# Cross-attention and a mixture of experts in one kernel: the row transposes moved ahead of the attention transposes, and the query product given another PSUM bank

## The chip, the cores and the metric

The kernel runs on one core of one Trainium2 chip. The metric is the device time of one execution, in microseconds. TensorE, VectorE, ScalarE, GpSimd and SyncE are called PE, DVE, ACT, POOL and SP, as the profile does; PEld is PE's loading of weights.

## The reference

Four batches of 1,024 rows with 256 features each go through a layer norm and a cross-attention with 16 heads over 77 context rows, then through a layer norm, one shared expert and the two best of seven routed experts.

```python
def _L0_xattn_ref(x, context, context_mask, Wq, Wk, Wv, Wo):
    q = (x @ Wq).reshape(B, N, HEADS, hd).transpose(0, 2, 1, 3)
    k = (context @ Wk).reshape(B, M, HEADS, hd).transpose(0, 2, 1, 3)
    v = (context @ Wv).reshape(B, M, HEADS, hd).transpose(0, 2, 1, 3)
    scores = jnp.einsum('bhid,bhjd->bhij', q, k) * scale
    scores = jnp.where(context_mask[:, None, None, :], scores, max_neg)
    out = jnp.einsum('bhij,bhjd->bhid', jax.nn.softmax(scores, axis=-1), v)
    return out.transpose(0, 2, 1, 3).reshape(B, N, DIM) @ Wo

x = x + _L0_xattn_ref(_layernorm(x, axis=-1), ctx_768, mask_BxS2_bf1, Wq, Wk, Wv, Wo)
x = x + _L0_ffn_ref(_layernorm(x, axis=-1), ...)   # shared SwiGLU + top 2 of 7 routed SwiGLUs, width 1024
```

## The kernel before

Phase A is the attention, in 32 tiles of 128 rows; phase B is the experts, in blocks of 256 rows. The change touches phase A alone. The program is written by hand, engine by engine: every engine has its own instruction stream, runs it in order, and waits on semaphores with `wait_ge`.

Phase A is a software pipeline. In step i each engine works on several tiles at once: `has(o)` says whether tile i + o exists and `tile(o)` is its number. On PE one step is, in order:

- `score`: the raw scores of tile i + 1, from the query `qT`, in four row groups j = 0 to 3, each into its own PSUM bank `G0 + j` (L511). DVE takes the maximum of each bank (`maximum`, L954) and splits it into `top`.
- `score_T` and `subtract_top`: the transposed scores of tile i less the transposed maximum (`top_T`), into banks 4 to 7 (L519, L526). ACT makes the exponentials of them (`soften`, L740).
- `attend`: tile i - 1's exponentials times its values, into bank `G0` (L535). ACT copies it to `o_s`.
- In steps 8, 12, ..., 28 and 32 also `route_group` (L550), the router's logits of four tiles; in the step behind it one transpose more (L600). Both use the upper half of the bank of the attention transposes.
- The attention transposes: two transposes of `att` of tile i - 2, into bank `G0 + 1` (L554). DVE copies them to `attT` (semaphore `pe_ot`, L979).
- The row transposes: two of the normalised rows `xn` of tile i + 2, and two of the second norm's rows `xn2` of tile i - 4, into bank `G0 + 2` (L554 too, since a helper records them). One ACT copy takes all to `both_T` (semaphores `pe_rows` and `ac_rows`, L734).
- One transpose of `top` of tile i + 1, into the first quarter of bank `G0 + 3` (L614). ACT copies it to `top_T` (semaphore `ac_top`, L734; `top_T` lies in `hid_lo`, so the profile calls this copy `hid_lo<-ps`).
- Four transposes of `o_s` (L618), which DVE normalises to `att`.
- `query`: the query of tile i + 2 from `both_T`, eight products into bank `G0 + 3`, behind the quarter with the transposed maximum (L542). It waits for `ac_rows` and for `ac_top`. DVE copies it to `qT` (L1004), and the next step's `score` waits for that.
- The output product from `attT` (L644), tile i - 2. In the next step DVE adds it to the input rows (L969); `score_T` writes the bank that this addition reads and waits for it (`dv_x1`).

DVE's order in a step is: the addition (L969), the four maxima (L954) and `top`, the copy to `attT`, the norm statistics of the rows that come in (L945, L948), reciprocal and normalisation of the attention (L991, L993), the statistics of the second norm (L945, L948), the copy to `qT`. In a step with `route_group` a copy (L975) stands ahead of `attT`, in the step behind it one of the logits (L977).

ACT's order is: normalise `xn`, normalise `xn2`, two `soften`, the copy to `o_s`, the copy to `both_T`, the copy to `top_T`, two `soften`.

Steps -2 to 3 fill the pipeline (some operations are missing, and the values of batches 0 to 3 are projected in steps -2 to 2, L498). In the text below, a plain step is one of the 14 from 4 to 29 with neither addition, a group step is one of the six with `route_group` (8, 12, ..., 28), and a logits step is one of the six behind them (9, 13, ..., 29). Steps 30 to 35 drain it; between the last ones the first products of phase B stand (L686).

Of the kernel before, what the change touches and what calls it, by code (L numbers as in the profile page):

```python
# [26 lines left out]
P = 128  # L27
B, N, D = 4, 1024, 256
# [24 lines left out]
GROUP = 4  # L53
# [17 lines left out]
def cut(o, n):  # L71
    return slice(o, o + n)
# [8 lines left out]
def program(nc, x, ctx_w, mask, mask_t, experts, consts, token_no, pads, out):  # L81
# [5 lines left out]
    with ExitStack() as stack:  # L87
# [6 lines left out]
        def sems(name, n):  # L94
# [5 lines left out]
        ident_s, wq_f, wo_f, wr_f, head_s, valsel_f, upper_f, expert_f = (  # L100
            consts_s[:, cut(e - n, n)] for e, n in zip(ends, CONST_COLS))
        wq_s, wo_s, wr_s, expert_s = (a.rearrange("p (k n) -> p k n", k=2) for a in (wq_f, wo_f, wr_f, expert_f))
# [37 lines left out]
        att = sb("att", [P, D])  # L140
        probT = (probT_0, sb("probT_1", [P, RG, 4 * P]))
        both_T = sb("both_T", [P, 1 + GROUP, KT * P])
        xnT = both_T[:, 0, :].rearrange("p (k n) -> p k n", k=KT)
# [40 lines left out]
        qT = sb("qT", [P, 2, KT * P])  # L184
# [5 lines left out]
        ps = stack.enter_context(nc.psum_tensor("ps", [P, 8, 512], F32))  # L190
        G0, S0 = 0, RG
# [4 lines left out]
        logits_T = routes[:, cut(KEY_COLS, P)]  # L196
# [21 lines left out]
        pe_rows, pe_qp, pe_ot, pe_wo, pe_r = (sem(n) for n in ("pe_rows", "pe_qp", "pe_ot", "pe_wo", "pe_r"))  # L218
        pe_s, pe_top, pe_st, pe_o, pe_back = (sem(n) for n in ("pe_s", "pe_top", "pe_st", "pe_o", "pe_back"))
        ac_rows, ac_o, ac_top, ac_exp = (sem(n) for n in ("ac_rows", "ac_o", "ac_top", "ac_exp"))  # L220
        dv_max, dv_hi, dv_top, dv_ont, dv_qt = (sem(n) for n in ("dv_max", "dv_hi", "dv_top", "dv_ont", "dv_qt"))
        dv_rc, dv_norm, dv_x1, dv_l, dv_wide, dv_rt, dv_lg = (sem(n) for n in ("dv_rc", "dv_norm", "dv_x1", "dv_l", "dv_wide", "dv_rt", "dv_lg"))
# [71 lines left out]
        def grouped(i):  # L294


            return i % GROUP == 0 and 2 * GROUP <= i <= TILES

        def banks(i):

            return (S0 + 3, G0, S0 + 2) if i > TILES else (G0 + 1, G0 + 2, S0)
# [181 lines left out]
        def _(pe):  # L485
            mm = nc.tensor.matmul
# [20 lines left out]
            def score(batch, slot):  # L507

                for half in range(KT):
                    for j in range(RG):  # L510
                        i = mm(ps[:, G0 + j, cut(half * 2 * M, 2 * M)], qT[row_group(j), slot, cut(half * P, P)],  # L511
                               keys[row_group(j), batch, half, :], start=True, stop=True)
                i.then_inc(pe_s, 1)
# [25 lines left out]
            def query():  # L539
                for half in range(KT):  # L540
                    for k in range(KT):
                        i = mm(ps[:, G0 + 3, cut(P + half * P, P)], wq_s[:, k, cut(half * P, P)], xnT[:, k, :],  # L542
                               start=k == 0, stop=k == KT - 1)
                i.then_inc(pe_qp, 1)

# [6 lines left out]
            def transpose_rows(dst, src):  # L552
                for k in range(KT):
                    i = nc.tensor.transpose(dst[:, cut(k * P, P)], src[:, cut(k * P, P)], ident_s)  # L554
                return i

            def step(s, has, tile, batch):
                if has(1):
                    pe.wait_ge(dv_qt, tile(1) + 1)
                    if tile(1) == 0:  # L560
                        pe.wait_ge(dv_keys, 1)
                    if has(-2):
                        pe.wait_ge(dv_norm, tile(-2) + 1)
                    if has(-3):
                        pe.wait_ge(dv_ont, tile(-3) + 1)
                    score(batch(1), (s + 1) % 2)
                if has(0):
                    if tile(0) < B:
                        pe.wait_ge(dv_vals, tile(0) + 1)
                    if tile(0) == 0:  # L570
                        pe.wait_ge(dv_minus, 1)
                    if has(-1):
                        pe.wait_ge(ac_exp, 4 * tile(-1) + 4)
                    if has(-3):
                        pe.wait_ge(dv_x1, tile(-3) + 1)
                    score_T(batch(0), s % 2)
                    pe.wait_ge(ac_top, tile(0) + 1)
                    subtract_top()
                if has(-1):
                    if has(1):  # L580
                        pe.wait_ge(dv_max, 4 * tile(1) + 1)
                    elif has(-2):
                        pe.wait_ge(dv_norm, tile(-2) + 1)
                    if not has(0):
                        pe.wait_ge(ac_exp, 4 * tile(-1) + 4)
                    attend(batch(-1), (s + 1) % 2)
                if has(-2):
                    pe.wait_ge(dv_norm, tile(-2) + 1)
                    if has(1):
                        pe.wait_ge(dv_max, 4 * tile(1) + 2)  # L590
                    elif has(-3):
                        pe.wait_ge(dv_ont, tile(-3) + 1)
                    if grouped(tile(0)):
                        pe.wait_ge(ac_rows, tile(0) + 2)
                        if tile(0) == 2 * GROUP:
                            pe.wait_ge(dv_wide, 1)
                        route_group()
                    if grouped(tile(-1)):
                        pe.wait_ge(dv_rt, tile(-1) // GROUP - 1)
                        nc.tensor.transpose(ps[:, banks(tile(0))[0], cut(D, P)], logits_T, ident_s)  # L600
                    transpose_rows(ps[:, banks(tile(0))[0], 0:D], att[:]).then_inc(pe_ot, 1)
                if has(2) or has(-LX):
                    if has(1):
                        pe.wait_ge(dv_max, 4 * tile(1) + 3)
                    if has(2):
                        pe.wait_ge(ac_xn, tile(2) + 1)
                        i = transpose_rows(ps[:, banks(tile(0))[1], 0:D], xn[:, s % 2, :])
                    if has(-LX):
                        pe.wait_ge(ac_xn2, tile(-LX) + 1)
                        i = transpose_rows(ps[:, banks(tile(0))[1], D:2 * D], xn2[:, s % 2, :])  # L610
                    i.then_inc(pe_rows, 1)
                if has(1):
                    pe.wait_ge(dv_top, tile(1) + 1)
                    nc.tensor.transpose(ps[:, G0 + 3, 0:P], top[:].rearrange("p j n -> p (j n)").bitcast(F32), ident_s).then_inc(pe_top, 1)  # L614
                if has(-1):
                    pe.wait_ge(ac_o, tile(-1) + 1)
                    for n in range(4):
                        i = nc.tensor.transpose(ps[:, G0, cut(n * P, P)], o_s[:, n, :], ident_s)  # L618
                    i.then_inc(pe_back, 1)
                if has(-LX) and tile(-LX) >= GROUPED:  # L620
                    pe.wait_ge(ac_rows, tile(0) + 3)
                    if tile(-LX) > GROUPED:
                        pe.wait_ge(dv_l, tile(-LX) - GROUPED)
                    for k in range(KT):
                        last = mm(ps[:, S0 + 1, 0:E], xn2T[:, s % GROUP, k, :], wr_s[:, k, :], start=k == 0, stop=k == KT - 1)
                    last.then_inc(pe_r, 1)
                if has(2):
                    pe.wait_ge(ac_rows, tile(2) + 1)
                    if has(1):
                        pe.wait_ge(ac_top, tile(1) + 1)  # L630
                    query()
                    if tile(2) == 0:
                        pe.wait_ge(ld_values, 16)
                        project_values(0)
                if has(-2):
                    pe.wait_ge(dv_ont, tile(-2) + 1)
                    if tile(-2) == 0:
                        pe.wait_ge(ld_const, 32)
                    if has(0):
                        pe.wait_ge(ac_exp, 4 * tile(0) + 1)  # L640
                    elif has(-3):
                        pe.wait_ge(dv_x1, tile(-3) + 1)
                    for k in range(KT):
                        last = mm(ps[:, banks(tile(0))[2], 0:D], attT[:, k, :], wo_s[:, k, :], start=k == 0, stop=k == KT - 1)  # L644
                    last.then_inc(pe_wo, 1)
                if has(1) and 0 < tile(1) < B:
                    pe.wait_ge(ac_exp, 4 * tile(0) + 3)
                    project_values(tile(1))
# [229 lines left out]
        def _(dv):  # L878
# [82 lines left out]
            def step(s, has, tile):  # L961
# [39 lines left out]
                    key_values()  # L1001
                if has(2):
                    dv.wait_ge(pe_qp, tile(2) + 1)
                    V.tensor_copy(qT[:, s % 2, :], ps[:, G0 + 3, cut(P, D)]).then_inc(dv_qt, 1)  # L1004
                if has(2) and tile(2) == 0:
                    lay_values(0)
                if has(1) and 0 < tile(1) < B:
# [223 lines left out]
```

## Time and profile before

| | |
|---|---|
| median of 3 runs | 1210.6 us (1208.03 to 1211.51) |
| the profiled execution | 1206.39 us, its span 1204.6 us |
| PE busy | 1149.9 us (95%) |
| DVE busy | 586.6 us (49%) |
| ACT busy | 457.1 us (38%) |
| POOL busy | 359.3 us (30%) |
| mean granted clock of TensorE | 0.993 |
| phase A, to the last draining step | about the first 263 us of the span |

The busy shares are means over the two phases. The change lies within the first fifth of the span, so its stretch has to be read by itself. The ends of matmuls are modelled: where one matmul seems to start before its forerunner has ended, the difference of two starts is the pace.

### The profile page before, as it was taken

What the parts mean: (1) busy time and instruction counts of PE and PEld (TensorE: products, weight loads), DVE (VectorE), ACT (ScalarE), POOL (GpSimd) and SP (SyncE); (2) the same over time, 40 slices, a digit from 0 to 9 for tenths busy, and PEclk for the clock granted to TensorE, in tenths of its full rate; (3) what the DMA queues carried; (4) which work ended last, traced back from release to release, by engine and by line L of the source; (5) the groups of instructions that cost most, each with busy time, mean ns of one, the idle gap of its engine ahead of it and who ended that gap; (6) DMA issues with size and microseconds to landing.
All of it is one profiled execution on the core that took longest, in us unless ns stands there. A gap on an engine that the chain in (4) does not pass through costs nothing.

```text
span 1204.6 us, 29979 instructions
## 1 busy us (share of the span) xinstructions
PE 1149.9 (95%) x11602; PEld 1104.6 (92%) x11603; DVE 586.6 (49%) x1285; ACT 457.1 (38%) x810; POOL 359.3 (30%) x473
## 2 busy tenths in 40 slices
PE   5999999979999999999999999999999999999995
PEld 3778778779999999998999999999999999999995
DVE  4667677637533333354346354543346346343342
ACT  1566666654332233243225243432233234223221
POOL 1244344320477200003223323133223223223222
PEclk9999999999999999999999999999999999999998
DMA  5133333242422111114212433322124121112111
GB/s 207 47 95 98 99 94 98 78 151 91 150 54 53 40 39 52 52 27 145 28 29 36 132 79 88 109 48 32 21 34 135 23 34 31 26 31 35 22 31 18
DMA packets 66729, 81.00 MB, mean 67 GB/s; under 512 B 18136, under 2 KB 60632, under 8 KB 65624
## 3 DMA queue, kind: packets, MB, share of 16 engines
q1 hardware_dynamic: 48976, 41.13, 11.6%
q0 software_dynamic: 16160, 19.22, 9.9%
q10 hardware_dynamic: 1528, 19.75, 4.2%
q8 instruction: 45, 0.74, 0.3%
q14 instruction: 20, 0.16, 0.1%
HBM read 53.26 MB, written 27.03 MB: 67 GB/s over the span
## 4 chain that ended last, share of the span: by engine, by line
PE 90%; issue 3%; DMA 2%; ACT 2%; DVE 1%; POOL 1%; POOLq 0%; ACTq 0%; DVEq 0%
PE ps L686 48%; PE ps L672 24%; PE ps L542 3%; PE ps L519 3%; PE ps L535 2%; PE ps L644 2%; PE ps L554 2%; PE ps L511 2%; PE ps L658 1%; DMA out_rows<-arena,rows_s 1%; PE ps L526 1%; ACT hid_lo L734 1%; DMA routes<-in_ctx_w 1%; ACT both_T L734 0%; PE ps L492 0%
## 5 line engine op out<-in xcount | busy, mean ns | idle before, releaser
L686 PE MATMUL ps<-xT_hi,w_hi 128*128 128x256 f32 x1664 | 472.1, 284 | 2.8 <-DVE arena L1040 2.8
L686 PE MATMUL ps<-xT_hi,w_lo 128*128 128x256 f32 x1664 | 471.6, 283 | 0.0
L686 PE MATMUL ps<-xT_lo,w_hi 128*128 128x256 f32 x1664 | 471.6, 283 | 0.0
L803 ACT ACTIVATE arena<-ps 128x512 f32<-128x512 f32 x208 | 124.5, 598 | 534.8 <-PE ps L686 534.8
L686 PEld LDWEIGHTS ps<-xT_hi,w_hi 128*128 128x128 f32 x1664 | 320.2, 192 | 3.2 <-issue 2.2
L686 PEld LDWEIGHTS ps<-xT_hi,w_lo 128*128 128x128 f32 x1664 | 320.2, 192 | 0.0
L686 PEld LDWEIGHTS ps<-xT_lo,w_hi 128*128 128x128 f32 x1664 | 320.1, 192 | 0.1
L1040 DVE TENSOR_TENSOR arena<-arena,ps 128x512 f32<-128x512 f32 x208 | 142.8, 687 | 329.6 <-PE ps L686 326.0
L452 POOL DMA_INDIRECT out_rows<-arena,rows_s x74 | 119.4, 1614 | 433.0 <-DVE rows_s L1063 388.4
L672 PE MATMUL ps<-w_hi,hid_hi 128*128 128x256 f32 x832 | 239.2, 287 | 0.2 <-issue 0.2
L672 PE MATMUL ps<-w_lo,hid_hi 128*128 128x256 f32 x832 | 235.9, 284 | 0.0
L672 PE MATMUL ps<-w_hi,hid_lo 128*128 128x256 f32 x832 | 235.9, 283 | 0.0
L672 PEld LDWEIGHTS ps<-w_hi,hid_hi 128*128 128x128 f32 x832 | 160.2, 193 | 0.6 <-issue 0.6
L672 PEld LDWEIGHTS ps<-w_hi,hid_lo 128*128 128x128 f32 x832 | 160.2, 193 | 0.0
L672 PEld LDWEIGHTS ps<-w_lo,hid_hi 128*128 128x128 f32 x832 | 160.0, 192 | 0.0
L734 ACT ACTIVATE hid_hi<-arena 128x512 fp32r<-128x512 f32 x208 | 130.4, 627 | 59.4 <-DVE arena L1040 59.4
L1034 DVE TENSOR_TENSOR hid_lo<-arena,hid_hi 128x512 fp32r<-128x512 f32 x208 | 142.7, 686 | 5.3
L466 POOL DMA_INDIRECT arena<-xn_d,slots_g x72 | 75.3, 1046 | 172.3 <-DMA slots_g<-table_d 139.3
L442 POOL DMA_INDIRECT table_d<-pay,pos x64 | 66.2, 1035 | 72.4 <-DVE routes L1140 53.2
L1062 DVE TENSOR_SCALAR arena<-ps,slots_m 128x256 f32<-128x256 f32 x72 | 31.5, 479 | 108.3 <-PE ps L672 99.4
L954 DVE TENSOR_REDUCE smax<-ps 128x4 f32<-128x308 f32 x128 | 52.3, 470 | 9.3 <-PE ps L511 9.3
L404 POOL TENSOR_SCALAR mv<-mv 128x1 f32<-128x1 f32 x64 | 14.5, 227 | 140.7 <-DVE mv L948 138.4
(145 smaller groups left out, 1082.2 us busy)
## 6 DMA issues: line engine op xcount, KB each, us to landing
raw<-in_experts ACTq DMA_DIRECT2D x6, 3072.0 KB, 10.5
arena<-in_x SPq DMA_DIRECT2D x64, 128.0 KB, 3.5
raw<-in_experts SPq DMA_DIRECT2D x2, 3072.0 KB, 10.1
x_d<-x SPq DMA_DIRECT2D x32, 128.0 KB, 3.7
xn_d<-xn SPq DMA_DIRECT2D x32, 128.0 KB, 3.2
xT_d<-both_T SPq DMA_DIRECT2D x32, 128.0 KB, 2.1
arena<-xT_d SPq DMA_DIRECT2D x16, 256.0 KB
arena<-x_d SPq DMA_DIRECT2D x16, 256.0 KB, 2.9
```

Source lines behind the costliest of these rows:

```text
L442: po.indirect_dma_start(out=table_d, out_offset=bass.IndirectOffsetOnAxis(ap=pos[:, k, t:t + 1], axis=0), in_=pay[:, k, t, :], in_offset=N ...
L452: po.indirect_dma_start(out=out, out_offset=bass.IndirectOffsetOnAxis(ap=rows_s[:, t:t + 1], axis=0), in_=y[:, t, :], in_offset=None, comp ...
L466: po.indirect_dma_start(out=xin[:, t, :], out_offset=None, in_=xn2_d, in_offset=bass.IndirectOffsetOnAxis(ap=slots_g[:, t, 0:1], axis=0)). ...
L519: mm(ps[0:M, S0 + j, cut(q * P, P)], keys[row_group(j), batch, q // 2, cut(q % 2 * M, M)], qT[row_group(j), slot, cut(q // 2 * P, P)], sta ...
L542: i = mm(ps[:, G0 + 3, cut(P + half * P, P)], wq_s[:, k, cut(half * P, P)], xnT[:, k, :], start=k == 0, stop=k == KT - 1)
L672: i = mm(ps[:, Y_BANK + t, 0:D], a[:, f, cut(t * P, P)], w[par][:, cut(o, D)], start=f == 0 and n == 0, stop=f == FT - 1 and n == 2)
L686: i = mm(ps[:, bank, cut(f * BLK, BLK)], w[par][:, cut(o, P)], a[:, k, :], start=k == 0 and n == 0, stop=k == KT - 1 and n == 2)
L734: return nc.scalar.activation(dst, src, ACT.Copy)
L803: nc.scalar.activation(gate[:, p % 2, :], ps[:, GATE + p % 2, :], ACT.Silu).then_inc(b_silu[p], 1)
L954: V.tensor_reduce(smax[:, j, :], ps[:, G0 + j, 0:4 * M].rearrange("p (q k) -> p q k", k=M), AX.X, ALU.max).then_inc(dv_max, 1)
L1034: V.tensor_tensor(hid_lo[:, pair, :], hid[:, pair, :], hid_hi[:, pair, :].bitcast(F32), ALU.subtract).then_inc(b_hlo[p], 1)
L1040: V.tensor_tensor(hid[:, cut(2 * p, 2), :].rearrange("p f n -> p (f n)"), gate[:, p % 2, :], ps[:, UP + p % 2, :], ALU.mult).then_inc(b_h[ ...
```

## The change

PE's order: the row transposes and their waits now stand directly behind `attend` (and `route_group`); the attention transposes follow them, and the transposed logits with them. The query goes into columns 0 to 255 of bank `G0 + 2`, the bank of the third score group and of the row transposes, no longer into bank `G0 + 3` beside the transposed maximum. Its wait for `ac_top` is gone; `score`, which overwrites bank `G0 + 3`, has it now. DVE's copy to `qT` reads the other bank. No operation is added or taken away.

```diff
@@ query
-                        i = mm(ps[:, G0 + 3, cut(P + half * P, P)], wq_s[:, k, cut(half * P, P)], xnT[:, k, :],
+                        i = mm(ps[:, G0 + 2, cut(half * P, P)], wq_s[:, k, cut(half * P, P)], xnT[:, k, :],
@@ PE's step, ahead of score
                         pe.wait_ge(dv_ont, tile(-3) + 1)
+                    if has(0):
+                        pe.wait_ge(ac_top, tile(0) + 1)
                     score(batch(1), (s + 1) % 2)
@@ PE's step, behind attend
                         route_group()
-                    if grouped(tile(-1)):
-                        pe.wait_ge(dv_rt, tile(-1) // GROUP - 1)
-                        nc.tensor.transpose(ps[:, banks(tile(0))[0], cut(D, P)], logits_T, ident_s)
-                    transpose_rows(ps[:, banks(tile(0))[0], 0:D], att[:]).then_inc(pe_ot, 1)
                 if has(2) or has(-LX):
                     if has(1):
                         pe.wait_ge(dv_max, 4 * tile(1) + 3)
...
                     i.then_inc(pe_rows, 1)
+                if has(-2):
+                    pe.wait_ge(dv_norm, tile(-2) + 1)
+                    if grouped(tile(-1)):
+                        pe.wait_ge(dv_rt, tile(-1) // GROUP - 1)
+                        nc.tensor.transpose(ps[:, banks(tile(0))[0], cut(D, P)], logits_T, ident_s)
+                    transpose_rows(ps[:, banks(tile(0))[0], 0:D], att[:]).then_inc(pe_ot, 1)
@@ PE's step, ahead of query
                     pe.wait_ge(ac_rows, tile(2) + 1)
-                    if has(1):
-                        pe.wait_ge(ac_top, tile(1) + 1)
                     query()
@@ DVE's step
                     dv.wait_ge(pe_qp, tile(2) + 1)
-                    V.tensor_copy(qT[:, s % 2, :], ps[:, G0 + 3, cut(P, D)]).then_inc(dv_qt, 1)
+                    V.tensor_copy(qT[:, s % 2, :], ps[:, G0 + 2, 0:D]).then_inc(dv_qt, 1)
```

## Rows read from the trace of the kernel before

**Rows 1.** A stretch of the span: length, busy time of each engine (instructions), clock, DMA.
```profile
55.00:236.20 181.20, 171.13 (x3199) 143.78 (x3198) 127.58 (x400) 118.43 (x234) 77.35 (x207) 1.00 0.32 94
```
**Rows 2.** Waits (us, times, longest), 55 to 236.2 us; last row 0 to 400.
```profile
PE ps L542 <- ACT hid_lo L734: 10.1, 26, 0.4
PEld ps L511 <- DVE qT L1004: 9.0, 27, 0.3
...
PE ps L542 <- ACT hid_lo L734: 11.5, 28, 0.9
```
**Rows 3.** Timeline of PE, steps 11 and 12: start us, us, what.
```profile
106.52 0.44 PE L554 MATMUL ps<-consts_s,att 128*128 128x128 f32 x2
...
107.01 0.38 PE L554 MATMUL ps<-consts_s,xn 128*128 128x128 f32 x2
...
108.34 1.13 PE L542 MATMUL ps<-both_T,consts_s 128*128 128x128 f32 x8 [0.38 <-ACT hid_lo L734]
109.30 1.03 PE L644 MATMUL ps<-consts_s,attT 128*128 128x256 f32 x4
110.26 0.81 PE L511 MATMUL ps<-keys,qT 32*128 32x154 f32 x16
```
**Rows 4.** Timeline of ACT, step 11: o_s, both_T and top_T copies.
```profile
106.65 0.60 ACT L734 ACTIVATE arena<-ps 128x512 f32<-128x512 f32 x1
107.43 0.60 ACT L734 ACTIVATE both_T<-ps 128x512 f32<-128x512 f32 x1 [0.18 <-PE ps L554]
107.92 0.27 ACT L734 ACTIVATE hid_lo<-ps 128x128 fp32r<-128x128 f32 x1
```
**Rows 5.** Timeline of DVE, step 11, and the addition of step 12.
```profile
106.99 0.42 DVE L979 COPY attT<-ps 128x256 f32<-128x256 f32 x1 [0.65 <-PE ps L554]
...
109.50 0.42 DVE L1004 COPY qT<-ps 128x256 f32<-128x256 f32 x1
110.47 0.42 DVE L969 TENSOR_TENSOR x<-ps,arena 128x256 f32<-128x256 f32 x1 [0.54 <-PE ps L644]
```
**Rows 6.** Timeline of DVE, step 12, a group step.
```profile
114.48 0.41 DVE L979 COPY attT<-ps 128x256 f32<-128x256 f32 x1
...
115.39 0.18 DVE L948 BATCH_NORM_AGGREGATE mv<-stat 128x2 f32<-128x6 f32 x1 [0.16 <-DVE stat L945]
115.49 0.22 DVE L991 RECIPROCAL rsum<-ps 128x16 f32<-128x16 f32 x1
...
116.65 0.18 DVE L948 BATCH_NORM_AGGREGATE mv<-stat 128x2 f32<-128x6 f32 x1 [0.15 <-DVE stat L945]
116.79 0.42 DVE L1004 COPY qT<-ps 128x256 f32<-128x256 f32 x1
```
**Rows 7.** Timeline of PE, the score of step 13.
```profile
117.54 0.81 PE L511 MATMUL ps<-keys,qT 32*128 32x154 f32 x16
```
**Rows 8.** Timeline of DVE and PE, step 25 (logits), score of 26.
```profile
205.10 0.41 DVE L979 COPY attT<-ps 128x256 f32<-128x256 f32 x1
...
207.51 0.42 DVE L1004 COPY qT<-ps 128x256 f32<-128x256 f32 x1
...
208.27 0.81 PE L511 MATMUL ps<-keys,qT 32*128 32x154 f32 x16
```
**Rows 9.** Timeline where PE idles until DVE: steps -1 and 0, step 31.
```profile
26.51 0.42 DVE L1004 COPY qT<-ps 128x256 f32<-128x256 f32 x1 [2.40 <-PE ps L542]
26.99 1.03 PEld L511 LDWEIGHTS ps<-keys,qT 32*128 32x128 f32 x16 [0.81 <-DVE qT L1004]
...
242.18 0.42 DVE L969 TENSOR_TENSOR x<-ps,arena 128x256 f32<-128x256 f32 x1
...
242.72 0.91 PEld L519 LDWEIGHTS ps<-qT,keys 32*77 32x77 f32 x32 [1.52 <-issue]
```
**Rows 10.** Timeline of step 33, in the drain.
```profile
256.34 0.38 ACT L734 ACTIVATE both_T<-ps 128x256 f32<-128x256 f32 x1 [1.19 <-PE ps L554]
...
257.25 1.11 PE L644 MATMUL ps<-consts_s,attT 128*128 128x256 f32 x4
```

## The prediction

> **What bounds the kernel now.** I read the stretches first: from step 4 to step 29 phase A takes 181.2 us, and PE is busy for 171.1 of them at a granted clock of 1.00 [rows 1]. So PE all but fills phase A, and ten microseconds are open there. Phase B, the rest of the span, keeps its instructions and is left out of the sum. Then the waits: PE's idle time in this stretch is one wait, 26 times, 10.1 us in total, that of the query (L542) for ACT's copy of the transposed maximum [rows 2]. The change aims at it: the idle 0.38 us ahead of each query. The same view has PEld waiting 27 times for DVE's `qT`, 9.0 us, and PE itself not at all. That second wait is the one to watch: it ends when PE is ready anyway, but it shows who is next.
>
> Last I read the timeline of one step, engine by engine, for slack. The query starts at 108.34, the output product 0.96 behind it, and the score 0.96 behind that, at 110.26, with no idle time in front of either [rows 3]. That is PE's own pace (eight products of 0.12, four of 0.24), so the score is held by PE. On DVE the `qT` copy runs from 109.50 to 109.92, and the next score starts at 110.26 [rows 3, 5], 0.34 later. Where PE is truly idle until `qT`, the copy ends at 26.93 and the weights of the score load at 26.99 [rows 9]: 0.06 is the latency. So `qT` has 0.34 - 0.06 = 0.28 us to spare.
>
> **What the change gains at the query.** Of the three pairs of transposes behind `attend` the first runs from 106.52 to 106.96 and the last from 107.01 to 107.39; the middle one ends about halfway, at 107.17 [rows 3]. With the row pairs first, `pe_rows` comes at 107.17 in place of 107.39. ACT's `both_T` copy started 0.04 behind its pair, at 107.43, after 0.18 of idle time [rows 4]; it can start at 107.25 at the latest, since ACT is free then, and ends 0.60 later, at 107.85. The query needs nothing else. It may start at about 107.9 to 108.0, where PE has just finished its other transposes (it was idle for 0.38 before 108.34, so from 107.96). All of the 0.38 us goes. Taken alone: 26 x 0.38 = 10 us, and 11.5 with the two early steps that wait too [rows 2].
>
> **What the change costs at DVE.** The attention pair moves from the first place to the third: it ends at 107.39 in place of 106.96, so `pe_ot` and the copy to `attT` come 0.43 us later. Nothing on PE needs `attT` soon (the output product starts over 1.5 us later), but DVE runs in order, and behind this copy are queued the statistics of the incoming rows, the reciprocal, the normalisation, the second statistics, and the `qT` copy. From `attT` to the last of the statistics it takes 116.65 - 114.48 = 2.17 us, and the instruction behind such a row starts 115.49 - 115.39 = 0.10 later: 2.27 us from `attT` to the earliest `qT`, with DVE never idle but for its own link waits [rows 6]. In a logits step the transposed logits stay directly ahead of the attention pair, and in a group step the router's products stay ahead of both, so the shift is 0.43 in every step.
>
> The slack against it, by kind of step, is what `qT` waits now beyond 2.27 us, and the 0.28 behind it:
> - plain: 109.50 - 106.99 - 2.27 = 0.24, plus 0.28: 0.52 [rows 5, 3]. The score comes 0.43 - 0.52 = -0.09 us, earlier.
> - group: 116.79 - 114.48 - 2.27 = 0.04, plus 117.54 - 117.21 - 0.06 = 0.27: 0.31 [rows 6, 7]. The score comes 0.12 us later.
> - logits: 207.51 - 205.10 - 2.27 = 0.14, plus 208.27 - 207.93 - 0.06 = 0.28: 0.42 [rows 8]. The score comes 0.01 us later.
>
> From the score to the attention pair PE is dense and stays so, so these differences are those of the period: the loop that bounds a step is then PE from score to attention pair, and DVE from `attT` to `qT`. 14 x -0.09 + 6 x 0.12 + 6 x 0.01 = -0.5 us. PE still idles for some 0.3 us a step, but ahead of the score.
>
> **Small terms.** `score_T` waits for DVE's addition. In step 12 that ends at 110.89, 0.63 behind the score's start [rows 5], and in step 31 the load of `score_T` follows the addition's end, 242.60, by 0.12 [rows 9]; so it may hold `score_T` now, by a few hundredths, since the score's own products take about that long. With the score held by `qT`, the addition runs right behind the copy, ends 0.3 us sooner against the score, and no longer holds it. I put this between 0 and 0.05 a step and take 0.02: -0.5 us. Two early steps waited 11.5 - 10.1 = 1.4 us for `top_T` [rows 2], and DVE has room there. Of this between 0.3 (0.16 each, what `top_T` ends behind `both_T` [rows 4]) and 1.4 goes; nearer to the lower end, since `both_T` holds the query next: -0.4 us. In the drain, step 33 has no query: `both_T` started at 256.34 behind the last pair, and the logits and the output product at 257.25 hang on it [rows 10]; with the row pair in front of the attention pair it starts about 0.3 us earlier (a pair and a single transpose, by the pace of 0.12 each), and `attT` (0.2 later) just keeps up: -0.3 us. In step 32 the row pair waits for its normalised rows, and the attention pair now stands behind it, but so do the transposes of `o_s`, which bound that step already: 0.
>
> The moved waits: the rows need the third maximum and `xn2`, and PE idles ahead of no transpose now [rows 3], nor would it at a start 0.2 to 0.5 us earlier, since both are made while PE is at `score_T` and `attend`; `score`'s new wait for `ac_top` is for a copy that ended over two microseconds earlier (108.19 against 110.26 [rows 3, 4]). The queues of SP and POOL: the store of the transposed rows is released 0.2 us earlier, the two small chains of POOL 0.43 us later, and with them `xn2`, which ACT makes ahead of `soften` and PE wants only behind `attend`. DVE's `top` is finished before the transposes in either order. I cost all of that at nothing; were `xn2` late, the row pair would stall the attention pair behind it by the same amount, at most the 0.43 us a step.
>
> One price is not in the rows. `score` has a fourth semaphore to wait for. The single wait ahead of the score cost 0.06, the wait ahead of `score_T`, which has two semaphores, 0.12 [rows 9]. So a further wait costs between 0 and 0.06; the wait for `qT` is still the first of the list and the others are long fulfilled, so I take 0, and 26 x 0.06 = 1.6 us as the other end. The Trainium skill (Perfetto Trace Analysis, Identifying Dependency Chains) says that instructions that wait on several engines may get extra semaphore instructions in front of them. By that the moved wait isn't free but is put on just the instruction that now bounds the step. The two latencies agree with such a cost; whether this wait pays it no row here can show. By the page the sum would be near zero, and it stays within no change.
>
> **Sum.** -0.5 - 0.5 - 0.4 - 0.3 = -1.7 us. Against the profiled execution, 1206.39 us, that is 1204.7. This execution lies 4.2 us under the median of the runs, 1210.6, so the prediction is 1210.6 - 1.7 = 1208.9 us. A measurement of this kernel tells some 0.3% (3.6 us) from no change; so this is "no change".
>
> **The rivals.**
> - The whole gain. If DVE's order didn't bind, the score would follow PE at its pace and all of the 11.5 us would go: 1199.1 us. For it speaks that DVE is busy only 127.6 of 181.2 us in this stretch [rows 1]. Against it: the idle time lies ahead of `attT` and behind `qT`, not between them. Partly true, if the 2.27 us shrink when PE is never late (a reciprocal whose input is long ready, say): each 0.1 us a step is 2.6 us. Chance of more than 3.6 us less: 0.13.
> - Slower. The place is the score's wait for `qT`. If the 0.34 us between the two are a real latency and not slack (PEld is reported waiting for `qT` 27 times [rows 2]), only 0.24, 0.04 and 0.14 us stand against the 0.43, and the steps grow by 0.19, 0.39 and 0.29: 14 x 0.19 + 6 x 0.39 + 6 x 0.29 = 6.7 us, with the gains at both ends 6.0: 1216.6 us. It is slower than now once the latency is over about 0.12 us, and by a measurable 0.3% from some 0.26. Against it is the one free measurement, 0.06 [rows 9]. Chance: 0.11.
> - Nothing moves at the query, because `both_T` and not `top_T` had held it. `both_T` ended at 108.03 and the copy of the maximum at 108.19, and the query followed at 108.34 [rows 3, 4]; so 0.16 at the least is freed by the wait alone and the rest by the order. Even then DVE's chain sets the score, and the time is the forecast's.
>
> **How the numbers follow.** The forecast (with the third rival and the fourth wait's price, which end in the same place) has 0.76, the whole or partial gain 0.13, the slower one 0.11. These are the chances of same, faster and slower. Range: the forecast's own bounds are -3 us (0.05 more for each step) and +1.6 us (the fourth wait), with 1.5 us for what medians of such runs differ by: 1204.5 to 1212. To hold 8 in 10 with the part of the slower rival whose latency is only somewhat over 0.06, the upper end is 1213.5; the whole gain and the whole slip stay out.
>
> **What the profile after would show.** PE's wait for ACT ahead of L542 is gone or under 0.1 us. In its place PE's own idle time ahead of L511 is some 0.3 us, with DVE's `qT` as releaser, 26 times. DVE's idle time ahead of `attT` grows from 0.65 to about 1.1, that ahead of the addition (0.54 [rows 5]) goes, and `qT` starts 2.27 us behind `attT` in every kind of step. Score to score is 0.1 us shorter than now in plain steps, 0.1 longer than the 7.28 (110.26 to 117.54) in group steps [rows 3, 7], the same in logits steps. The stretch of 26 steps is 180.2 to 180.9 us in place of 181.2. The prediction is wrong if the waits ahead of L542 and L511 both vanish (the whole gain), or if the gap from `qT` to the score stays 0.3 us (slower).

## The result, and the profile after

The changed kernel takes 1202.05 us (median of 5 runs, 1198.24 to 1202.6), the kernel before 1210.6 us (5 runs, 1208.03 to 1211.51). The ratio is 0.993, with a 95% interval of 0.9915 to 0.9944: 0.7% faster, clear of no change, and below the range of the prediction (1204.5 to 1213.5). In a second comparison, on another chip, it was 1200.39 against 1206.56 us, ratio 0.9945 (0.9932 to 0.9957). So the change is worth between six and nine microseconds, where 1.7 were forecast. Every ratio below is against the kernel before in the same comparison.

What the profiles show of it lies in phase A. The stretches of the profile after, from the score of step 4 to that of step 30, and then phase B (length, busy time of PE, PEld, DVE, ACT, POOL, clock, DMA):

```profile
54.74:229.44 174.70, 165.39 (x3196) 142.76 (x3196) 122.37 (x400) 117.09 (x234) 76.74 (x206) 1.00 0.33 97
258.96:1200.30 941.34, 917.22 (x7587) 914.83 (x7587) 416.66 (x748) 306.27 (x511) 263.03 (x210) 0.99 0.25 57
```

The 26 steps take 174.7 us in place of 181.2 [rows 1], 6.5 less, where the forecast had 0.3 to 1.0. The drain behind them, up to the first long row of phase B's products, takes 29.52 us in place of 29.85 (-0.33; forecast -0.3), and the score of step 4 starts at 54.74 in place of 54.99. So phase B starts 7.1 us earlier, at 258.96 in place of 266.04. In the profiles of this study phase B lasts between 938.6 us (the one of before) and 941.3 us (the one after), and it differs by 1.9 us between two profiles of one kernel (941.3 and 939.4 us of the changed one); that is why the two profiled executions are only 4.3 us apart (1206.39 and 1202.05). Of the 8.55 us between the medians 7.1 are those of phase A; the rest is not explained by any row.

Waits in that stretch of the changed kernel (waiter, releaser, us, times, longest). Its line numbers from L614 on are a few higher than before: L646 is the output product, L971 the addition, L981 the `attT` copy, L1006 the `qT` copy:

```profile
PEld ps L511 <- DVE qT L1006: 20.3, 27, 1.2
DVE smax L956 <- PE ps L511: 15.3, 26, 0.6
DVE attT L981 <- PE ps L554: 12.3, 14, 0.9
PE ps L511 <- DVE qT L1006: 9.5, 26, 0.8
```

The 10.1 us ahead of L542 [rows 2] are gone, and PE now waits for `qT` instead, 26 times, 9.5 us. As forecast, the idle time wasn't removed but went from the query to the score. Yet the steps became much shorter. PE in steps 11 and 12 after:

```profile
104.77 0.38 PE L554 MATMUL ps<-consts_s,att 128*128 128x128 f32 x2
...
105.63 1.16 PE L542 MATMUL ps<-both_T,consts_s 128*128 128x128 f32 x8
106.62 1.03 PE L646 MATMUL ps<-consts_s,attT 128*128 128x256 f32 x4
107.92 0.81 PE L511 MATMUL ps<-keys,qT 32*128 32x154 f32 x16 [0.27 <-DVE qT L1006]
108.55 1.05 PE L519 MATMUL ps<-qT,keys 32*77 32x128 f32 x32
...
109.80 1.08 PE L535 MATMUL ps<-probT,vals 77*32 77x128 f32 x32
```

and DVE in the same steps:

```profile
105.19 0.42 DVE L981 COPY attT<-ps 128x256 f32<-128x256 f32 x1 [0.87 <-PE ps L554]
...
107.48 0.39 DVE L1006 COPY qT<-ps 128x256 f32<-128x256 f32 x1
107.79 0.42 DVE L971 TENSOR_TENSOR x<-ps,arena 128x256 f32<-128x256 f32 x1
108.80 1.63 DVE L956 TENSOR_REDUCE smax<-ps 128x4 f32<-128x308 f32 x4 [0.59 <-PE ps L511]
```

DVE does what was forecast: 2.29 us from `attT` to `qT`, and the score 0.05 behind the end of `qT` (107.87). DVE's idle time ahead of `attT` is 0.87 where about 1.1 was forecast: the loop of PE in between has become 0.2 shorter. What was not forecast stands in the other half of the loop. `score_T` starts 0.63 us behind the score. In the kernel before it was 0.78, and `attend` came 1.31 behind that, not 1.25 (PE of before, step 12, whose score is at 110.26 [rows 3]):

```profile
111.04 1.06 PE L519 MATMUL ps<-qT,keys 32*77 32x128 f32 x29
...
112.35 1.08 PE L535 MATMUL ps<-probT,vals 77*32 77x128 f32 x32
```

Median length of a step, score to score:

| | plain (14) | group (6) | logits (6) | 26 steps |
|---|---|---|---|---|
| before | 6.84 | 7.28 | 6.95 | 181.2 |
| forecast | 6.73 | 7.38 | 6.94 | 180.2 to 180.9 |
| after | 6.53 | 7.17 | 6.73 | 174.7 |

The forecast is too high by the same 0.20 or 0.21 us in every kind of step. 26 x 0.2 = 5.2 us is nearly all of the 5.5 us by which the stretch was missed (174.7 against 180.2).

### The profile page after: what moved, and what is told of

Same layout as the page of the kernel before. It is cut to its first block, busy times and chain, and to the rows that moved or that the text cites. A ratio compares the mean times of both kernels' runs of the same rounds, so it can differ in the third digit from the quotient of the medians.

```text
span 1200.3 us, 29985 instructions
## 1 busy us (share of the span) xinstructions
PE 1146.8 (96%) x11602; PEld 1106.7 (92%) x11603; DVE 581.1 (48%) x1285; ACT 455.1 (38%) x810; POOL 361.0 (30%) x473
## 3 DMA queue, kind: packets, MB, share of 16 engines
q0 software_dynamic: 16160, 19.22, 10.1%
## 4 chain that ended last, share of the span: by engine, by line
PE 86%; DVE 6%; issue 3%; DMA 2%; ACT 1%; POOL 0%; POOLq 0%; ACTq 0%; DVEq 0%
PE ps L688 48%; PE ps L674 24%; PE ps L535 2%; PE ps L519 2%; PE ps L511 2%; PE ps L554 2%; DVE stat L947 2%; PE ps L660 1%; DVE att L995 1%; DVE qT L1006 1%; PE ps L526 1%; PE ps L542 1%; DMA out_rows<-arena,rows_s 1%; DVE mv L950 1%; DMA routes<-in_ctx_w 1%
## 6 DMA issues: line engine op xcount, KB each, us to landing
raw<-in_experts SPq DMA_DIRECT2D x2, 3072.0 KB, 10.1
```

## The experiments

Theory 1: before the change `score_T` was held in every step by DVE's addition, which follows the output product, and the trace doesn't show it as idle time of PE. The change makes `qT` hold the score, the addition then runs while PE waits, and `score_T` comes at PE's own pace. Theory 2: the query's new bank makes products or copies faster by itself. Theory 3: DVE's chain from `attT` to `qT` isn't what bounds a step after the change.

One row of the kernel before speaks for theory 1 ahead of any run, that of the weight loads. PEld, step 12 before, and the same load after (each row holds the first of its 32 loads):

```profile
111.01 0.58 PEld L519 LDWEIGHTS ps<-qT,keys 32*77 32x77 f32 x20 [0.17 <-issue]
```

```profile
108.42 0.71 PEld L519 LDWEIGHTS ps<-qT,keys 32*77 32x77 f32 x22
```

Before, PEld stood idle for 0.17 us ahead of `score_T`, which the profile puts down to "issue" and not to DVE; in the stretch of the 26 steps that happens 25 times, 4.3 us in total. After the change it is gone, and the load follows the score's start by 0.50 in place of 0.75.

**The new bank alone** (order of the transposes as before):

```diff
-    i = mm(ps[:, G0 + 3, cut(P + half * P, P)], ...)     # query
+    i = mm(ps[:, G0 + 2, cut(half * P, P)], ...)
-    pe.wait_ge(ac_top, tile(1) + 1)                      # ahead of query; now ahead of score
-    V.tensor_copy(qT[:, s % 2, :], ps[:, G0 + 3, cut(P, D)])
+    V.tensor_copy(qT[:, s % 2, :], ps[:, G0 + 2, 0:D])
```

> The query's new bank and its moved wait alone, PE's order as before. Baseline rows: plain step 6.84 us, the query at 108.34, ACT's both_T done at 108.03. All theories: the query starts about 0.05 behind both_T, at 108.1, 0.23 earlier. DVE's chain is not shifted (earliest qT 109.26, so the score could start from 109.75), PE's pace puts the score at 110.03, so PE, not DVE, holds it. Theory 1 (DVE's addition holds score_T whenever PE holds the score): the addition keeps its distance of 0.78 from the score, because it still follows the output product; plain steps 6.61, the 26 steps 175.2 us instead of 181.2, in all about -6.3 us. Theory 2 (the new bank itself makes the products or copies faster): the score-to-score_T distance shrinks to 0.63 here too, plain steps 6.4, -11 us.

Measured: 1199.95 us, ratio 0.9942 (0.9928 to 0.9955); plain 6.61, group 7.05, logits 6.72, the 26 steps 175.2 us. PE of this kernel, steps 11 and 12:

```profile
104.50 1.16 PE L542 MATMUL ps<-both_T,consts_s 128*128 128x128 f32 x8
105.49 1.03 PE L644 MATMUL ps<-consts_s,attT 128*128 128x256 f32 x4
106.45 0.81 PE L511 MATMUL ps<-keys,qT 32*128 32x154 f32 x16
107.23 1.06 PE L519 MATMUL ps<-qT,keys 32*77 32x128 f32 x29
```

and DVE's addition:

```profile
106.66 0.42 DVE L969 TENSOR_TENSOR x<-ps,arena 128x256 f32<-128x256 f32 x1 [0.54 <-PE ps L644]
```

A plain step is 0.23 shorter, PE holds the score, and the distance to `score_T` is still 0.78, with the same bank as in the changed kernel. Theory 2 falls, theory 1 fits to the hundredth. The smaller part of the edit gives nearly as much as the whole of it: 6.0 of the 6.5 us in the 26 steps.

**The order alone** (query in the old bank, with its old wait):

```diff
+    i = mm(ps[:, G0 + 3, cut(P + half * P, P)], ...)     # query, as before
+    pe.wait_ge(ac_top, tile(1) + 1)                      # ahead of query, as before
```

> The order alone: row transposes first, attention transposes behind them, but the query stays in the fourth bank and waits for the copy of the transposed maximum. Theory 1: the query starts about 0.15 to 0.25 later than with both parts, but DVE's chain from attT sets qT and the score, and the addition runs right behind qT, so steps are as with both parts: 6.53 plain, 7.17 group, 174.7 us for the 26 steps, within 1 us of the changed kernel. Theory 2: the bank is what made the steps faster than forecast, so here they are as forecast, 6.73 plain, 180 us for the 26 steps, some 5 us slower than the changed kernel.

Measured: 1202.9 us, ratio 0.9962 (0.9949 to 0.9975); plain 6.63, group 7.26, logits 6.73, the 26 steps 176.2 us: 1.5 us more than with both parts. That is a little outside my "within 1 us", and the rows say why. DVE of this kernel:

```profile
107.25 0.39 DVE L1006 COPY qT<-ps 128x256 f32<-128x256 f32 x1
107.78 0.42 DVE L971 TENSOR_TENSOR x<-ps,arena 128x256 f32<-128x256 f32 x1
108.57 1.64 DVE L956 TENSOR_REDUCE smax<-ps 128x4 f32<-128x308 f32 x4 [0.36 <-PE ps L511]
```

and PE:

```profile
105.66 1.13 PE L542 MATMUL ps<-both_T,consts_s 128*128 128x128 f32 x8 [0.16 <-ACT hid_lo L736]
106.62 1.03 PE L646 MATMUL ps<-consts_s,attT 128*128 128x256 f32 x4
107.69 0.81 PE L511 MATMUL ps<-keys,qT 32*128 32x154 f32 x16
108.36 1.06 PE L519 MATMUL ps<-qT,keys 32*77 32x128 f32 x29
```

The query waits 0.16 for the transposed maximum, and its output product starts at 106.62, as in the changed kernel, but its `qT` copy runs 0.23 earlier (107.25 in place of 107.48), and the score with it. The addition follows the output product, 1.16 behind its start, and not the copy (0.53 behind `qT`'s start, where it is 0.31 in the changed kernel). So it is late against the score, and `score_T` is held a little, 0.67 behind the score. The addition explains this row, and with it the 1.5 us: `score_T` is held at 0.66 to 0.69 at the head of most plain and group steps, and they are 0.1 longer than in the changed kernel; at the head of the logits steps it starts at 0.63 or 0.64, and these are 6.73 in both. The comparison of these two runs also gave the changed kernel again, on their chip:

> The changed kernel once more, on the chip of these runs. Every theory: the same 26 steps of 174.7 us. What differs from its first profile is phase B's part of the span (941.3 us there, 938.6 in the profile of before), and shows how much of a difference of medians isn't phase A's.

Measured: 1200.39 us, the 26 steps 174.72 us, phase B 939.4 us. The 26 steps repeat to a few hundredths: 181.22 for a second profile of the kernel before, too (its expectation and its one time stand at the end of this section). The other parts need not. In this second profile of the changed kernel phase B is 1.9 us shorter than in the first. The start is 1.4 us shorter (step 4 at 53.35): PE's granted clock is back at 1.00 (2.4 GHz) from 0.50 (1.2 GHz) at 29 us, where that took until 34 us in the first profile. And the drain takes 31.09 us in place of 29.52, with a mean granted clock of 0.56 from 243.6 to 247.4 us (1.2 GHz for most of it), where the first profile has 1.00; in both PE had done the same products before, behind an idle time of 1.56 and 1.57 us.

**DVE's addition made later.** One or two reductions, whose result nobody reads, ahead of the addition of the changed kernel:

```diff
+    V.tensor_reduce(scratch[:, 60:61], wo_f[:, 0:D], AX.X, ALU.max)
     dv.wait_ge(pe_wo, n)
     V.tensor_tensor(x1[:, (s + 1) % 2, :], ps[...], xr[...], ALU.add)
```

> The changed kernel with one more reduction on DVE (256 elements to one, about 0.33 us, its result unused) directly ahead of the addition. In the changed kernel the addition ended at 108.21 and score_T could have loaded at 108.33, where it loaded at 108.55: 0.22 to spare. Theory 1 (score_T waits for the addition as soon as that is late): the addition ends 0.33 later, score_T starts 0.75 to 0.78 behind the score in place of 0.63, and the pace from score_T to attend goes back from 1.25 to 1.30: plain steps 6.65 to 6.70 (6.53 now), the 26 steps +3 to +4.5 us. If score_T's earlier start had another cause: no change, since DVE is idle for 0.59 behind the addition.

> The same with two such reductions (0.66 us). Theory 1: each further microsecond of the addition is now a microsecond of the step: score_T 1.08 to 1.11 behind the score, plain steps 6.97 to 7.03, the 26 steps +12 to +13 us. Another cause: less than +2 us.

Measured (one run each): 1204.99 and 1215.31 us; plain steps 6.71 and 7.04, the 26 steps 179.5 and 187.5 us, +4.8 and +12.8. The first is a little over the +3 to +4.5 expected, the second as expected. PE with one reduction:

```profile
108.95 0.81 PE L511 MATMUL ps<-keys,qT 32*128 32x154 f32 x16 [0.27 <-DVE qT L1007]
109.70 1.06 PE L519 MATMUL ps<-qT,keys 32*77 32x128 f32 x29
```

PE with two:

```profile
103.97 0.81 PE L511 MATMUL ps<-keys,qT 32*128 32x154 f32 x16 [0.28 <-DVE qT L1008]
105.04 1.06 PE L519 MATMUL ps<-qT,keys 32*77 32x128 f32 x29 [0.27 <-DVE x L973]
```

With one, `score_T` is back at 0.75, and PE shows no idle time at all ahead of it. With two it is at 1.07, and only 0.27 of the 0.44 us lost is called idle. The `score` row is 0.81 long by its modelled end, the pace of its products is 0.63, and a wait of up to 0.18 behind it is hidden. In both runs the load of `score_T` follows the addition's end by 0.12, as in the kernel before.

**The addition made earlier, in the kernel before.** The output product goes out in two column halves in two banks (one bank from step 32 on), and DVE adds a half as soon as it is there (not shown: two waits of PE that the halves bring, one more for the addition, in the drain, and one for a later exponential of ACT):

```diff
-    for k in range(KT):
-        last = mm(ps[:, banks(tile(0))[2], 0:D], attT[:, k, :], wo_s[:, k, :], ...)
-    last.then_inc(pe_wo, 1)
+    for h in range(2):
+        for k in range(KT):
+            last = mm(wo_out(tile(0), h), attT[:, k, :], wo_s[:, k, cut(h * P, P)], ...)
+        last.then_inc(pe_wo, 1)
...
+    dv.wait_ge(pe_wo, 2 * n - (tile(0) - 1 < TILES))     # 2n - 1, or 2n from one bank
+    V.tensor_tensor(x1[..., 0:P], wo_out(tile(0) - 1, 0), xr[..., 0:P], ALU.add)
+    dv.wait_ge(pe_wo, 2 * n)
+    V.tensor_tensor(x1[..., P:D], wo_out(tile(0) - 1, 1), xr[..., P:D], ALU.add).then_inc(dv_x1, 1)
```

> The kernel before, and only the addition's wait treated: the output product is made in two column halves in two banks, each half with its own semaphore step, and DVE adds each half when it is there. PE's work keeps its pace (eight products of 0.12 for four of 0.24), and the last half's addition takes some 0.29 in place of 0.42, so score_T would be free 0.05 before PE comes to it. Theory 1: score_T starts 0.63 behind the score in place of 0.78 and attend 1.25 behind that in place of 1.30, in steps that the change to transposes and banks doesn't touch: plain steps 6.64 in place of 6.84, the 26 steps 176.0 in place of 181.2. The wait of the query for the transposed maximum stays at 0.38. If the floor of 0.73 of the forecast is right: 6.80, at most -1.3 us.

Measured: 1201.98 us, ratio 0.9951 (0.9936 to 0.9965); plain 6.66, group 7.10, logits 6.77, the 26 steps 176.5 us. PE:

```profile
101.28 0.81 PE L515 MATMUL ps<-keys,qT 32*128 32x154 f32 x16
101.91 1.05 PE L523 MATMUL ps<-qT,keys 32*77 32x128 f32 x32
...
103.16 1.08 PE L539 MATMUL ps<-arena,vals 77*32 77x128 f32 x32
```

and DVE:

```profile
101.04 0.29 DVE L976 TENSOR_TENSOR x<-ps,arena 128x128 f32<-128x128 f32 x1
101.39 0.29 DVE L978 TENSOR_TENSOR x<-ps,arena 128x128 f32<-128x128 f32 x1
```

The distances are 0.63 and 1.25, those of the changed kernel, without either of its parts. This is the missing 0.2 us (0.18 in each kind of step), by itself, in the kernel before.

**The statistics of the incoming rows early**, on the changed kernel, moved from behind `attT` to behind the maxima, where DVE was idle:

```diff
     maximum(tile(1) + 1)
+    norm_stats(xa[:, (s + 3) % UNROLL, :], stat1[...], mv1[...], dv_bn1, dv_ag1, n)   # with its waits
 ...
     V.tensor_copy(attT[...], ps[...]).then_inc(dv_ont, 1)
-    norm_stats(xa[:, (s + 3) % UNROLL, :], stat1[...], mv1[...], dv_bn1, dv_ag1, n)
```

> The changed kernel with DVE's statistics of the incoming rows (0.92 us) moved ahead of the copy to attT, into DVE's idle 0.87 us. If DVE's chain from attT to qT is what bounds a step after the change, qT comes 0.46 to 0.5 us earlier (it is then held by the query's end, 0.31 less than now at the earliest by PE), and the score is PE's again: its wait of 0.27 (plain) to 0.47 (group) goes, plain steps 6.2 to 6.3, the 26 steps about 167 us, -7 to -8 us against the changed kernel. If instead the score's wait is latency or the addition's wait comes back (0.78 in place of 0.63 between score and score_T), only half of it or less: 6.4, -3 us.

Measured: 1193.82 us, ratio 0.9897 (0.9882 to 0.9911); plain 6.39, group 6.84, logits 6.41, the 26 steps 169.0 us, 5.7 less than the changed kernel. The plain step is that of the second of the two outcomes that I had named (6.4), the gain lies between the two (-3 and -7 to -8): DVE's chain was the bound (theory 3 falls), and once it is shorter PE holds the score in most steps and the addition is back. PE:

```profile
104.59 0.81 PE L511 MATMUL ps<-keys,qT 32*128 32x154 f32 x16
105.37 1.06 PE L519 MATMUL ps<-qT,keys 32*77 32x128 f32 x29
```

and DVE:

```profile
104.80 0.42 DVE L971 TENSOR_TENSOR x<-ps,arena 128x256 f32<-128x256 f32 x1 [0.33 <-PE ps L646]
```

The distance is 0.78 again; the addition waits for the output product.

**Both remedies** on the changed kernel:

> Both remedies on the changed kernel: the statistics of the incoming rows early (e6) and the output product and addition in halves. In e6 PE had no wait left but score_T's, 0.78 behind the score. Theory 1: it goes to 0.63 and 1.25, plain steps 6.20 in place of 6.40, the 26 steps 162 to 163 us in place of 167.6, about 5 us under e6, some 18 us under the kernel before. PE is then dense in a plain step. If DVE becomes the bound (one instruction more a step), 6.3.

Measured: 1190.23 us (1188.67 to 1190.75), ratio 0.9846 (0.9832 to 0.986); plain 6.21, group 6.65, logits 6.21, the 26 steps 164.2 us, and no wait of PE in any of them after step 4. This is the fastest of all kernels here, 1.5% under the one before. The plain steps are as forecast; the sum of 162 to 163 was too low by a slip. It started from 167.6 us for the kernel with the early statistics, whose 26 steps measured 169.0; from there the gain is 4.8, and about 5 was forecast.

**Where a remedy does nothing.** The same two edits on kernels of which theory 1 says whether they can help:

> The changed kernel with the output product and the addition in halves. There qT holds the score, and the addition was already off the path. So the halves give nothing: plain 6.53, group 7.17, the 26 steps 174.5 us, within 1 us of the changed kernel. If the addition still held score_T somewhere: 172 or less.

Measured: 1200.18 us, ratio 0.9927 (0.9904 to 0.9951); plain 6.53, group 7.17, logits 6.73, the 26 steps 174.3 us. Nothing. The waits of PE in its 26 steps:

```profile
PE ps L515 <- DVE qT L1015: 8.3, 25, 0.5
```

> The query's bank alone (e1) with the output product and the addition in halves. In e1 the score and score_T are PE's and the addition's: so the halves give their 0.2 a step: plain 6.41, group 6.85, logits 6.53, the 26 steps 170 us, 5 us under e1 and under the changed kernel, though the order of the transposes is the old one.

Measured: 1195.91 us, ratio 0.9894 (0.9874 to 0.9913); plain 6.43, group 6.87, logits 6.54, the 26 steps 170.5 us, and no wait of PE. The halves give 4.7 us with the old order of the transposes and 0.4 with the new one. So with the addition out of the way the order part of the change costs 3.8 us (174.3 against 170.5).

> The kernel before with the incoming statistics early, as in e6. There qT had 0.52, 0.31 and 0.42 us to spare and PE was held by the wait for the transposed maximum. If that is right: nothing, 26 steps of 181 us, within 1 us. If DVE's chain had already been part of the bound: 2 us or more less.

Measured (one run): the 26 steps 181.22 us, as before. The time, 1210.82 us, is higher, and two parts of that can be read: phase B took 940.4 us, and step 4 starts 2.5 us later, at 57.50. That delay is one of the clock: it is at 0.50 (1.2 GHz) from 22 to 39 us, and the `score_T` row of step 1 is 1.93 us long, where it is 1.11 in the kernel before. Steps 0 and 1, up to the score at 43.34, are 3.4 us longer than before, and those behind them are not.

> The kernel before, profiled once more. Every theory: the same 26 steps of 181.2 us. It shows what phase B and the drain differ by from one execution to the next (phase B was 938.6 in the first profile of before and 939.2 to 941.3 in the others).

Measured (one run): 1207.21 us, the 26 steps 181.22 us, the drain 29.85 us, both as in the first profile; phase B 939.3 us.

## Why the prediction was wrong, step by step

- **The query's wait goes.** Right. No wait of PE ahead of L542 in the 26 steps; the query starts 0.86 us behind the attention pair's start (104.77 to 105.63), with no gap.
- **DVE's chain takes over the bound.** Right, with its size: 2.27 to 2.29 us from `attT` to `qT` in most steps (2.27 forecast), 0.05 from `qT` to the score (0.06). The statistics moved early shorten the steps by 0.14 to 0.33 us after the change and by nothing before it.
- **The fourth wait ahead of the score costs nothing.** Right: 0.05 from the end of `qT` to the score, with it in place. The Trainium skill (Perfetto Trace Analysis, Identifying Dependency Chains) says that an instruction that waits on several engines may get extra semaphore instructions in front of it. Whether it did here no row shows; a further wait, long fulfilled, had no price. Why the load of `score_T` follows its own last wait by 0.12 was not tried.
- **The start and the drain.** The drain is right where no slower stretch falls into it: 29.85 us in both profiles of the kernel before, 29.52 in the first of the changed one (31.09 in the second, with its slower stretch), and 29.47 to 29.52 with the early statistics, the halves or both on the changed kernel, 29.76 to 29.85 in the three further kernels with the old order that have no such stretch. The start can't be told: the first profile of the changed kernel gained 0.25 us up to step 4 and the second 1.6, but PE came to full pace at different times, at 34 and at 29 us, and at about 31 in the kernel before (by its rows, `score_T` of step 0 being 1.93 us long in all three; its granted clock reads 1.00 all the while).
- **"I put this between 0 and 0.05 a step and take 0.02."** This is the step that failed: the term of `score_T`'s wait for the addition. It measured 0.15, with another 0.06 from `score_T` to `attend`, which goes and comes with it in every run (1.25 where `score_T` is at PE's pace, 1.31 where it is held): 0.21 a step. In place of 0.5 us it is worth 26 x 0.21 = 5.5 us of the 6.5. The prediction named the wait but judged that the addition could hold `score_T` only "by a few hundredths, since the score's own products take about that long", a few hundredths less than the 0.75 to 0.78 at which `score_T` was seen. No row gave that time; the products alone take 0.63. With it falls the sentence that PE is "dense" from the score to the attention pair. The rows that would have told had been read: `score_T`'s load follows the addition's end by 0.12, in step 12 (110.89 and 111.01) just as in step 31 where PE is seen idle [rows 5, 9], and PEld stands idle ahead of it. From step 4 to step 30 the lag is 0.12 in 25 of 27 steps, 0.11 and 0.13 in the others. That equality is the mark of a wait, whatever PE's idle column says.
- **The sum over step kinds.** With the term corrected (-0.21 in place of -0.02 a step) the forecast's own -0.09, +0.12 and +0.01 become -0.30, -0.09 and -0.20; measured are -0.31, -0.11 and -0.22.
- **The range.** Its lower end doesn't follow from its terms. The -3 us are counted from the kernel before (-1.7 and 26 x 0.05), but were taken off the forecast, so the 1.7 went in twice. From the terms it is 1210.6 - 3.0 - 1.5 = 1206.1, and the miss is larger than it looks against 1204.5.
- **The rivals.** Not the whole gain: PE still waits 9.5 us, for `qT`. Not the latency: 0.05. Most of the gain that came is from a wait that the change doesn't touch, and that I had named and priced at a tenth.

## What to carry to other kernels

A row without idle time ahead of it may still have waited: compare its start, and that of its weight load, with the end of what it waits for. If that lag is the same in every step and equals the lag seen where the engine plainly idles, the wait is the bound, however busy the row in front looks by its modelled end. Where two waits lie one behind the other on one engine, price a change by removing both: here either remedy alone gave 4.7 to 5.7 us or next to nothing (0.4 and 0), depending on which wait was then last, and the order part of the change cost 3.8 us once the other wait was gone. And an engine that is busy for only 70% of the steps (122.4 of 174.7 us) can bound them by the order of its instructions; moving two statistics into its gap gave 5.7 us.

## What the runs showed that I had not expected

- The modelled end of a row of 16 small fp32 products reaches 0.18 us beyond its pace (0.81 against 0.63), and hides that much of a wait. With a delay of 0.44 us the profile called 0.27 idle.
- When `score_T` is released late, its 32 products and what follows are slower by 0.06 too (1.31 in place of 1.25 to `attend`): the rows are then split as 29, 1, 3 and 15 instead of 32 and 16. Why, was not tried.
- The 26 steps repeat within 0.02 us between executions (181.20, 181.22; 174.70, 174.72), while phase B moves by up to 2.8 us, and the start and the drain move with the clock. For a change in phase A the stretch says more than the median.
